# Sending the expert shares through DRAM, and doing gate, top two and shares one step ahead

## The chip, the cores and the metric

The kernel runs on one core of a Trainium2 chip. The metric is the device time of one execution in microseconds (us), lower is better. The engines go by their short names: PE is TensorE (matrix products), DVE is VectorE, ACT is ScalarE, POOL is GpSimd, SP is SyncE, which here does nothing but issue DMAs and wait.

## What is computed

A layer of a graph network over 10,000 nodes of width 512, and behind it a mixture of 8 small experts with one shared expert. The change touches the second part only:

```
gate_logits = einsum('sbd,de->sbe', x, Wg) + bg
weights, selected = top_k(gate_logits, 2)
weights = softmax(weights)
comb = einsum('sbk,sbke->sbe', weights, one_hot(selected, 8))
h = relu(einsum('sbd,edf->sbef', x, W1) + b1)          # 8 experts, f = 64
y = einsum('sbef,efd->sbed', h, W2) + b2
out = einsum('sbe,sbed->sbd', comb, y)
hs = relu(einsum('sbd,df->sbf', x, Ws1) + bs1)         # the shared expert
out = out + 1/2 * (einsum('sbf,fd->sbd', hs, Ws2) + bs2)
```

Its x is the layer-normalised row, and the result is added to the row itself. `comb` holds what is called the shares here: for each row, the weight of each of the 8 experts, six of them zero.

## The kernel before, in words

Three stages follow one another: `scan_and_edges` (to about 490 us), `combine_nodes` (to about 697 us) and `experts` (to the end). `combine_nodes` leaves in DRAM a tensor `zbuf` with what is to be added to each row of x, before a batch normalisation whose factors it finds last. It also lays out the experts' weights and a table `pick_expert`.

`experts` works on 20 groups of 512 rows (4 tiles of 128 rows; the last group has 272 rows). The first four steps and the last four are written out, the ones between run in a hardware loop of four steps a turn (`in_fours`). Each engine has its own program of steps, and semaphores tie them. The order within a step is written by hand, and each engine takes its instructions strictly in that order.

The data is kept transposed, with features on partitions and the group's 512 rows along the free axis. The product with the first weights takes 5 chunks of 128 outputs. Four hold two experts each (64 features a piece), and the fifth (`SH`) holds the gate's 8 columns and the shared expert. fp32 values are split into a high and a low part, so a chunk is 4 x 3 = 12 matmuls of 128x512 (`hidden`) and an output tile is 14 (`output`).

What belongs to group i, for the parts that the change moves:

- `SH` chunk on PE into `gate_bank` (`hidden(i, s, SH, ...)`), its eviction by ACT to `logits_T` and `shared_relu` and its split (`shared_high` on ACT, `shared_low` on DVE).
- PE turns `logits_T` into rows. DVE finds the top two of each row (`max`, `max_index`), ACT takes the exponential of their difference, and DVE works out the shares through some ten small instructions and writes their high and low parts to `comb_in`.
- PE transposes `comb_in`, and ACT evicts the result (32 partitions) to `hid_low[0:COMB, s, SH]`, where it also serves as the operand of the expert's bias.
- `spread(i, s, c)`: one matmul of 128x512 per chunk with the 0/1 table `pick_expert`, which copies the two experts' shares of chunk c over 64 partitions each, into `spread_bank`.
- `weigh(c)` on DVE multiplies the relu's result with `spread_bank`. `hidden_high` (ACT) and `hidden_low` (POOL) then split the product, and `output(i)` on PE uses it in step i+1.

Before the change all of that happens in step i itself. The layer norm of group i+2 (`add_z`, `add_shift`, `statistics` on DVE) and the transposes of group i+1 run beside it.

SP's program of step i is: load x of group i+2 (`load_x`, which waits until the buffer's earlier group i-2 is stored), load z of group i+3 (`load_z`), store group i-1 (`store`, which waits for the last of its four output tiles on DVE). All of them go out on one queue.

Of the kernel before, what the change touches and what calls it, by code (L numbers as in the profile page):

```python
# [111 lines left out]
def gnn_moe_kernel(nc, t, out):  # L112
    z = Sizes(t)
    gsum = nc.dram_tensor("gsum", [z.ZT * P, z.RW], F32, kind="Internal").ap()
    zbuf = nc.dram_tensor("zbuf", [z.NG * z.GN, z.D], F32, kind="Internal").ap()
    with ExitStack() as ctx:
# [17 lines left out]
        with ExitStack() as scope:  # L134
            experts(nc, scope, z, t, bank, ident, bn2_rows, ring, ew, zbuf, out)
# [934 lines left out]
class ExpertWeights:  # L1070
# [7 lines left out]
    def __init__(self, z, sb):  # L1078
        self.HALF, self.SH, self.CH = P // 2, z.HC, z.HC + 1
        self.COMB = 32  # L1080
        assert z.F == self.HALF and 2 * z.NE < self.COMB
        self.w_in_high, self.w_in_low = (sb(n, [P, z.DC, self.CH * P], F32R) for n in ("w_in_high", "w_in_low"))
        self.w_out_high, self.w_out_low = (sb(n, [P, self.CH, z.D], F32R) for n in ("w_out_high", "w_out_low"))
        self.b_hidden = sb("b_hidden", [P, self.CH])
        self.expert_no = sb("expert_no", [P, z.GT, z.NE])
        self.pick_expert = sb("pick_expert", [P, z.HC, P], F32R)


def combine_nodes(nc, scope, z, t, bank, ident, node_affine, attn_rows, bias_rows, bn2_rows, ring, ew, gsum, zbuf):
# [19 lines left out]
    pick = [sb(f"pick{k}", [COMB, HC, P]) for k in range(2)]  # L1109
    no_weight = sb("no_weight", [P, HC * P])  # L1110
# [164 lines left out]
    def _(pool):  # L1275
# [12 lines left out]
        nc.gpsimd.memset(pick[0][:], 1.0)  # L1288
        po.then(nc.gpsimd.memset(pick[1][:], 1.0))
        for k in range(2):  # L1290
            po.then(nc.gpsimd.affine_select(out=pick[k][:], in_=pick[k][:], compare_op=ALU.is_ge, fill=0.0,
                                            base=k * NE * F, pattern=[[P, HC], [1, P]], channel_multiplier=-F))
            last = nc.gpsimd.affine_select(out=pick[k][:], in_=pick[k][:], compare_op=ALU.is_ge, fill=0.0,
                                           base=F - 1 - k * NE * F, pattern=[[-P, HC], [-1, P]],
                                           channel_multiplier=F)
        last.then_inc(tables, 1)
# [76 lines left out]
    def _(dve):  # L1373
# [42 lines left out]
        def split_low(i):  # L1416
# [4 lines left out]
            if i == W_IN:  # L1421
                dve.wait_ge(e_loaded, 16 * LOADS)
                dve.wait_ge(tables, 4)
# [15 lines left out]
            if i == W_OUT + CH + 1:  # L1439
                nc.vector.tensor_scalar(ew.pick_expert[:].rearrange("p c m -> p (c m)"), no_weight[:], 0.0, None,  # L1440
                                        ALU.mult)
                o.then(nc.vector.tensor_copy(ew.expert_no[:], iota_i[:]))
                o.then(nc.vector.tensor_tensor(ew.pick_expert[0:COMB], pick[0][:], pick[1][:], ALU.add))
# [4 lines left out]
        nc.vector.memset(no_weight[:], 0.0)  # L1448
# [114 lines left out]
def experts(nc, scope, z, t, bank, ident, bn2_rows, ring, ew, zbuf, out):  # L1563
# [3 lines left out]
    def sem(name):  # L1567
# [6 lines left out]
    b_hidden, expert_no, pick_expert = ew.b_hidden, ew.expert_no, ew.pick_expert  # L1574
# [17 lines left out]
    logits_T = sb("logits_T", [NE, GN])  # L1592
# [5 lines left out]
    comb = sb("comb", [P, GT, NE])  # L1598
    comb_high = sb("comb_high", [P, GT, NE], F32R)
    comb_in = sb("comb_in", [P, GT, P])  # L1600
    shared_relu = sb("shared_relu", [P, GN])
# [16 lines left out]
    hidden_done, relu_ready, weights_spread, product_ready, hid_high_ready, hid_low_ready = map(  # L1618
        sem, ("hidden_done", "hidden_relu_ready", "weights_spread", "product_ready",
              "hid_high_ready", "hid_low_ready"))  # L1620
# [3 lines left out]
    gate_bank, spread_bank = bank[6], bank[7]  # L1624
# [9 lines left out]
    def _(sp):  # L1634
# [18 lines left out]

        def store(i, r):
# [23 lines left out]
    def _(pool):  # L1678
# [22 lines left out]
        def step(i, r):  # L1701
# [7 lines left out]

            if next_group(z, i, 2):  # L1710
                scale(i + 2, s)
# [10 lines left out]
    def _(act):  # L1722
# [17 lines left out]

        layernorm(0, 0, range(GT))
        for tile in range(GT):
            high(0, 0, tile)

        def step(i, r):
# [10 lines left out]
            def hidden_high(c):  # L1756
# [4 lines left out]
            act.wait_ge(gate_done, i + 1)  # L1761
            nc.scalar.activation(logits_T[:, 0:width], gate_bank[0:NE, 0:width], ACT.Identity,
                                 bias=b_hidden[0:NE, SH:CH]).then_inc(logits_ready, 1)

            wait_unless_first(act, shared_low, i)
            nc.scalar.activation(shared_relu[HALF:P, 0:width], gate_bank[HALF:P, 0:width], ACT.Relu,
                                 bias=b_hidden[HALF:P, SH:CH]).then_inc(shared_ready, 1)
            act.wait_ge(shared_ready, i + 1)
            nc.scalar.activation(hid_low[HALF:P, s, SH, 0:width], shared_relu[HALF:P, 0:width], ACT.Copy)
            nc.scalar.activation(hid_high[HALF:P, s, SH, 0:width], shared_relu[HALF:P, 0:width], ACT.Copy  # L1770
                                 ).then_inc(shared_high, 1)
# [10 lines left out]
            act.wait_ge(comb_transposed, i + 1)  # L1782
            nc.scalar.activation(hid_low[0:COMB, s, SH, 0:width], gate_bank[0:COMB, 0:width], ACT.Copy
                                 ).then_inc(comb_ready, 1)
            if more:
                high(i + 1, 1 - s, 2)
            relu(1)
# [14 lines left out]
    def _(dve):  # L1802
# [59 lines left out]

        def output(i, r, tile):
# [28 lines left out]
        normalise(1, 1, o)  # L1892
        BASE = o.n
        TOP, FINISH = 10, 2

        def step(i, r):
            s = r % 2
            width = sum(group_tiles(z, i))
            nt = len(group_tiles(z, i))
            last_group = isinstance(i, int) and i == NG - 1  # L1900
            so = Order(dve, dve_order3, BASE + (TOP + FINISH) * i - (FINISH if last_group else 0))
            more = next_group(z, i, 1)
            two_more = next_group(z, i, 2)
            later = (r + 2) % 4

            def weigh(c):

                dve.wait_ge(relu_ready, HC * i + c + 1)
                dve.wait_ge(weights_spread, HC * i + c + 1)

                wait_unless_first(dve, hid_low_ready, HC * i + c - 1)
                nc.vector.tensor_tensor(product[:, c % 2, 0:width], relu_out[:, c, 0:width],  # L1912
                                        spread_bank[:, 0:width], ALU.mult).then_inc(product_ready, 1)

            def lows(*tiles):
                if more:
                    for tile in tiles:
                        low(i + 1, 1 - s, tile)

            dve.wait_ge(shared_high, i + 1)  # L1920
            nc.vector.tensor_tensor(hid_high[0:HALF, s, SH, 0:width], shared_relu[HALF:P, 0:width],  # L1921
                                    hid_high[HALF:P, s, SH, 0:width], ALU.subtract).then_inc(shared_low, 1)
# [6 lines left out]
            for tile in range(nt):  # L1929
                last = nc.vector.max_index(top_at[:, tile, :], top[:, tile, :], logits_rows[:, tile, :])  # L1930
# [196 lines left out]
```

## Time and profile before

| | us |
|---|---|
| median of 3 runs | 1344.52 |
| lowest and highest run | 1344.38, 1348.38 |
| profiled execution, its own time | 1343.55 |
| span of that execution | 1341.6 |
| PE busy in the span | 1201.0 (90%) |
| DVE busy | 911.1 (68%) |
| ACT busy | 648.4 (48%) |
| POOL busy | 626.3 (47%) |

Busy time is the time in which an engine executes an instruction. Matmuls overlap by pipelining, so one lasts about 0.4 us by the record while the next starts 0.23 us later. The profiled execution's own time is 2 us above its span, which runs from its first instruction to its last.

### The profile page before, as it was taken

To read this page: it belongs to the slowest core of one execution; us is meant where nothing else is said; L and a number is where in the kernel's file an instruction comes from. 1 tells how busy PE (TensorE), PEld (TensorE's weight loads), DVE (VectorE), ACT (ScalarE), POOL (GpSimd) and SP (SyncE) were. 2 spreads that over 40 slices of the span, in tenths; PEclk is the share of its full clock that TensorE was granted. 3 is DMA by queue.
4 is the path that set the end of the run, shared out by engine and by line. 5 is a ranking of instruction groups with operands and counts; after the bars stand their busy time and mean duration, and the time that the engine had idled before them with its cause. 6 is when DMAs were issued, how large, how long until landed. Compare 5 with 4: busy or idle time off the path is not lost. (4 is left out here: it accounts for less than half of the span.)

```text
span 1341.6 us, 16634 instructions
## 1 busy us (share of the span) xinstructions
PE 1201.0 (90%) x5315; PEld 830.3 (62%) x5315; DVE 911.1 (68%) x2393; ACT 648.4 (48%) x1050; POOL 626.3 (47%) x509
## 2 busy tenths in 40 slices
PE   5978899999999968688854899999999999999998
PEld 1412477777788832122113788888888888888886
DVE  7576777767677627588868777776667777777632
ACT  3464656655566605577633444444444444444431
POOL 5798466767677532133243333343444333434310
PEclk9989999999999988899986999999999999999999
DMA  9999488877787649999823022223233222222111
GB/s 347 372 338 316 153 218 149 154 149 143 144 146 145 100 72 279 345 399 391 282 109 126 32 94 95 95 95 122 103 124 122 94 95 94 94 94 87 69 43 48
DMA packets 116222, 217.24 MB, mean 162 GB/s; under 512 B 14649, under 2 KB 19797, under 8 KB 116144
## 3 DMA queue, kind: packets, MB, share of 16 engines
q1 hardware_dynamic: 98224, 173.72, 37.0%
q0 software_dynamic: 17920, 42.61, 17.6%
q8 instruction: 33, 0.54, 0.2%
q14 instruction: 45, 0.37, 0.1%
HBM read 133.69 MB, written 82.62 MB: 161 GB/s over the span
## 5 line engine op out<-in xcount | busy, mean ns | idle before, releaser
L1707 POOL TENSOR_TENSOR hid_low<-work,hid_high 128x512 fp32r<-128x512 f32 (+1 forms) x80 | 108.0, 1350 | 365.8 <-ACT hid_high L1758 365.8
L468 POOL DMA_INDIRECT gsum<-arena,scatter_at x80 | 128.5, 1607 | 87.4 <-issue 87.4
L2009 PE MATMUL bank<-y_high,w_in_high 128*128 128x512 f32 (+1 forms) x400 | 160.2, 400 | 1.4 <-DVE y_low L1858 1.4
L2050 PE MATMUL bank<-w_out_high,hid_high 128*128 128x512 f32 (+1 forms) x395 | 157.5, 399 | 0.7 <-issue 0.7
L2009 PE MATMUL bank<-y_high,w_in_low 128*128 128x512 f32 (+1 forms) x400 | 156.9, 392 | 0.0
L2009 PE MATMUL bank<-y_low,w_in_high 128*128 128x512 f32 (+1 forms) x400 | 156.7, 392 | 0.0
L1008 PE MATMUL bank<-w_high,sum_high 128*128 128x512 f32 x320 | 125.4, 392 | 1.0 <-DVE w_low L826 1.0
L1008 PE MATMUL bank<-w_low,sum_high 128*128 128x512 f32 x320 | 125.6, 393 | 0.0
L1008 PE MATMUL bank<-w_high,sum_low 128*128 128x512 f32 x320 | 125.5, 392 | 0.0
L2050 PE MATMUL bank<-w_out_low,hid_high 128*128 128x512 f32 (+1 forms) x316 | 124.9, 395 | 0.0
L2050 PE MATMUL bank<-w_out_high,hid_low 128*128 128x512 f32 (+1 forms) x316 | 124.9, 395 | 0.0
L1303 POOL TENSOR_TENSOR square_sum<-square_sum,z_square 128x512 f32<-128x512 f32 x39 | 52.5, 1346 | 131.2 <-ACT z_square L1335 131.2
L1693 POOL TENSOR_TENSOR ring<-ring,bn_rows 128x512 f32<-128x512 f32 (+1 forms) x79 | 109.3, 1416 | 0.1
L1912 DVE TENSOR_TENSOR work<-work,bank 128x512 f32<-128x512 f32 (+1 forms) x80 | 53.8, 673 | 77.3 <-ACT work L1753 50.1
L990 PE MATMUL bank<-same,h_high 128*128 128x256 f32 x320 | 83.5, 297 | 23.6 <-DVE h_low L740 23.4
L871 PE MATMUL bank<-ring,node_affine 128*1 128x512 f32 (+1 forms) x158 | 75.9, 625 | 29.9 <-POOL node_affine L417 29.9
L1753 ACT ACTIVATE work<-bank,b_hidden 128x512 f32<-128x512 f32 (+1 forms) x80 | 54.0, 675 | 96.2 <-PE bank L2009 96.0
L1758 ACT ACTIVATE hid_high<-work 128x512 fp32r<-128x512 f32 (+1 forms) x80 | 49.8, 623 | 94.3 <-DVE work L1912 94.3
L492 ACT ACTIVATE h_square<-ring,node_affine 128x512 f32<-128x512 f32 (+1 forms) x79 | 59.6, 807 | 73.7 <-DVE node_affine L602 60.1
L431 POOL DMA_INDIRECT ring<-in_x,src_col x80 | 80.4, 1005 | 23.7 <-issue 20.0
L2009 PEld LDWEIGHTS bank<-y_high,w_in_high 128*128 128x128 f32 x400 | 76.3, 191 | 17.2 <-DVE y_low L1858 1.8
L2009 PEld LDWEIGHTS bank<-y_high,w_in_low 128*128 128x128 f32 x400 | 76.0, 190 | 16.9
(274 smaller groups left out, 2767.5 us busy)
## 6 DMA issues: line engine op xcount, KB each, us to landing
ring<-in_x SPq DMA_DIRECT2D x55, 1024.0 KB, 10.3
gsum<-zeros SPq DMA_DIRECT2D x20, 1056.0 KB, 13.7
sum_in<-gsum SPq DMA_DIRECT2D x19, 1056.0 KB, 8.6
out<-ring SPq DMA_DIRECT2D x19, 1024.0 KB, 4.3
ring<-zbuf SPq DMA_DIRECT2D x17, 1024.0 KB, 7.7
zbuf<-ring SPq DMA_DIRECT2D x15, 1024.0 KB, 6.7
dst_row<-in_dst SPq DMA_DIRECT2D x39, 128.0 KB, 4.3
zbuf<-z_late SPq DMA_DIRECT2D x2, 1024.0 KB, 11.9
```

What stands on the lines that cost most here:

```text
L431: nc.gpsimd.indirect_dma_start(edge_x[:, j % RING, b, :], None, x[:, :], bass.IndirectOffsetOnAxis(ap=src_col[:, 2 * j + b:2 * j + b + 1], ...
L468: nc.gpsimd.indirect_dma_start(gsum[:, :], bass.IndirectOffsetOnAxis(ap=scatter_at[:, j % 4, b:b + 1], axis=0), rows_out[:, j % 4, b, :], ...
L492: nc.scalar.activation(h_square[0:n, square_slot(J, k), :], node_x[0:n, slot[J], k, :], ACT.Square, bias=node_affine[0:n, a, 1:2], scale=n ...
L871: last = nc.tensor.matmul(x_bank[0:1, :], node_affine[0:n, a, 0:1], node_x[0:n, slot[J], k, :], start=(a == 0), stop=(a == z.FULL), skip_g ...
L990: last = nc.tensor.matmul(bank[2 * s + half][:, c % 2 * EDGES:(c % 2 + 1) * EDGES], part[:, s, a, c * P:(c + 1) * P], same[:, j % 3, a, :] ...
L1008: last = nc.tensor.matmul(bank[4 + 2 * s + b][:], m[:, s, k, at], w[:, k, :], start=(k == 0 and m is sum_high and w is w_high), stop=(k == ...
L1693: nc.gpsimd.tensor_tensor(z_in[0:n, s, tile, :], z_in[0:n, s, tile, :], bn2_rows[0:n, 0, :], ALU.mult).then_inc(scaled, 1)
L1707: nc.gpsimd.tensor_tensor(hid_low[:, s, c, 0:width], product[:, c % 2, 0:width], hid_high[:, s, c, 0:width], ALU.subtract).then_inc(hid_lo ...
L1753: nc.scalar.activation(relu_out[:, c, 0:width], hid_bank[c % 2][:, 0:width], ACT.Relu, bias=b_hidden[:, c:c + 1]).then_inc(relu_ready, 1)
L1912: nc.vector.tensor_tensor(product[:, c % 2, 0:width], relu_out[:, c, 0:width], spread_bank[:, 0:width], ALU.mult).then_inc(product_ready, 1)
L2009: last = nc.tensor.matmul(psum[:, 0:width], w[:, k, c * P:(c + 1) * P], m[:, s, k, 0:width], start=(k == 0 and m is y_high and w is w_in_h ...
L2050: last = nc.tensor.matmul(out_bank[tile % 2][0:n, :], m[:, s, k, at], w[:, k, :], start=(k == SH and m is hid_high), stop=(k == order[-1] ...
```

## The change

For each group, the shares no longer reach the 128 partitions through four matmuls. ACT evicts them a second time, to `comb_T` (8 partitions). SP stores these 8 rows (16 KB) to a DRAM tensor `shares`, waits for that, and loads them back with two DMAs that repeat each row over 64 partitions, 512 KB each, into `share`. `weigh` multiplies with `share`, which lies in SBUF, where `spread_bank` lay in PSUM.

The `SH` chunk, its eviction, the logits' transposes, the top two, the exponential and the shares of group i+1 now run in step i. For group 0 they run ahead of step 0. On PE the `SH` chunk of the next group stands behind output tile 2, the logits' transposes behind chunk 2, and the transposes of `comb_in` right behind chunk 0 and the first y transposes.

On SP, the store of the shares and its two loads stand between `load_x(i+2)` and `load_z(i+3)`. POOL waits for the shares of group i before it scales z of group i+2. The table `pick_expert` and what builds it in `combine_nodes` go away (5 of POOL's instructions with `memset` and `affine_select`, and 3 on DVE, with one `memset`).

```diff
+        def spread_shares(i, s):
+            width = sum(group_tiles(z, i))
+            sp.wait_ge(comb_ready, i + 1)
+            sp.dma_start(shares[s, :, 0:width], comb_T[:, 0:width]).then_inc(share_saved, 16)
+            wait_unless_first(sp, product_ready, HC * i)
+            sp.wait_ge(share_saved, 16 * i + 16)
+            for e in range(2):
+                sp.dma_start(share[e * HALF:(e + 1) * HALF, :, 0:width],
+                             shares[s].rearrange("(c e) n -> e c n", e=2)[e, :, 0:width].partition_broadcast(HALF)
+                             ).then_inc(share_loaded, 16)
...
             if next_group(z, i, 2):
                 load_x(i + 2, (r + 2) % 4)
+            spread_shares(i, r % 2)
             if next_group(z, i, 3):
                 load_z(i + 3, (r + 1) % 2)
...
+            pool.wait_ge(comb_in_ready, i + 1)
             if next_group(z, i, 2):
                 scale(i + 2, s)
```

ACT's step (its first two lines hold the added eviction):

```diff
-            act.wait_ge(gap_ready, i + 1)
-            nc.scalar.activation(ratio[:, 0:nt], gap[:, 0:nt], ACT.Exp).then_inc(ratio_ready, 1)
+            act.wait_ge(comb_transposed, i + 1)
+            wait_unless_first(act, share_saved, 16 * i)
+            nc.scalar.activation(comb_T[:, 0:width], gate_bank[EXACT:EXACT + NE, 0:width], ACT.Copy
+                                 ).then_inc(comb_ready, 1)
+            nc.scalar.activation(hid_low[0:COMB, s, SH, 0:width], gate_bank[0:COMB, 0:width], ACT.Copy)
             if more:
                 layernorm(i + 1, (r + 1) % 4, (2, 3))
...
             relu(1)
             hidden_high(0)
+            hidden_high(1)
             if more:
-                high(i + 1, 1 - s, 3)
+                gate_and_shared(i + 1, 1 - s)
             relu(2)
-            hidden_high(1)
+            if more:
+                ratios(i + 1)
             hidden_high(2)
+            if more:
+                shared_parts(i + 1, 1 - s)
```

DVE's wait in `weigh`, and PE's step:

```diff
-                dve.wait_ge(weights_spread, HC * i + c + 1)
+                dve.wait_ge(share_loaded, 32 * i + 32)
...
-            pe.wait_ge(y_low_ready, count_of(i, len(tiles)))
-            hidden(i, s, SH, gate_bank, gate_done)
             expert_chunk(i, s, 0)
...
-            transposes(2)
+            output(i - 1, 1 - s, 0)
+            transposes(2, 3)
+            output(i - 1, 1 - s, 1)
             expert_chunk(i, s, 1)
-            spread(i, s, 0)
             output(i - 1, 1 - s, 2)
-            transposes(3)
+            if more:
+                gate_and_shared(i + 1, 1 - s)
             expert_chunk(i, s, 2)
-            spread(i, s, 1)
+            if more:
+                logits_to_rows(i + 1)
             output(i - 1, 1 - s, 3)
-            spread(i, s, 2)
             expert_chunk(i, s, 3)
-            spread(i, s, 3)
```

How the instructions stand in a row, at three places. First SP, steps 1 to 3 of the expert stage, before: `ring<-zbuf` is the load of z, `ring<-in_x` that of x, `out<-ring` the store of a group; in brackets what the DMA waits for.

```order
L1640 DMA ring<-in_x 128x4x512
L1650 DMA ring<-zbuf 128x4x512 [waits x_z_added]
L1658 DMA out<-ring 128x4x512 [waits out_ready]
L1640 DMA ring<-in_x 128x4x512 [waits saved0]
L1650 DMA ring<-zbuf 128x4x512 [waits x_z_added]
```

The same place on SP now, `shares<-of_expert` being the store of the shares and `share<-shares` the two loads that repeat them:

```order
L1628 DMA ring<-in_x 128x4x512
L1646 DMA shares<-of_expert 8x512 [waits comb_ready]
L1651 DMA share<-shares 64x4x512 [waits share_saved,product_ready]
L1651 DMA share<-shares 64x4x512
L1638 DMA ring<-zbuf 128x4x512 [waits x_z_added]
L1659 DMA out<-ring 128x4x512 [waits out_ready]
L1628 DMA ring<-in_x 128x4x512 [waits saved0]
L1646 DMA shares<-of_expert 8x512 [waits comb_ready]
```

Three DMAs and two waits have come between the load of x and the load of z, and the load of x stays first, behind the store of two groups earlier.

Second place, DVE from the first product with the shares (`work<-work,...`) on, step 1, before. `ring<-ring,bn_rows` is `add_shift`, `ring<-ring,bank` an output tile, `y_low` a split of y:

```order
L1912 TENSOR_TENSOR work<-work,bank 128x512
L1858 TENSOR_TENSOR y_low<-bank,y_high 128x4x128
L1824 TENSOR_TENSOR ring<-ring,bn_rows 128x512 x2
L1869 TENSOR_TENSOR ring<-ring,bank 128x512
L1858 TENSOR_TENSOR y_low<-bank,y_high 128x4x128
L1824 TENSOR_TENSOR ring<-ring,bn_rows 128x512
L1832 BN_STATS ln_stats<-ring 128x6 x2
L1912 TENSOR_TENSOR work<-work,bank 128x512
```

The same place now:

```order
L1981 TENSOR_TENSOR work<-work,share 128x512
L1846 TENSOR_TENSOR ring<-ring,bn_rows 128x512 x2
L1981 TENSOR_TENSOR work<-work,share 128x512
L1846 TENSOR_TENSOR ring<-ring,bn_rows 128x512
L1854 BN_STATS ln_stats<-ring 128x6 x2
L1897 TENSOR_TENSOR ring<-ring,bank 128x512
L1846 TENSOR_TENSOR ring<-ring,bn_rows 128x512
L1854 BN_STATS ln_stats<-ring 128x6 x2
```

The splits of y have gone ahead of the first product, and the second product has moved up to three instructions behind the first.

Third place, the end of DVE's step 1, before: from the end of the statistics (`ln_mv`, `ln_rstd`) to the last product.

```order
L1839 BN_AGGR ln_mv<-ln_stats 128x2 x4
L1842 TENSOR_SCALAR ln_rstd<-ln_mv 128x4
L1869 TENSOR_TENSOR ring<-ring,bank 128x512
L1912 TENSOR_TENSOR work<-work,bank 128x512
L1849 SCALAR_TENSOR_TENSOR ln_shift<-ln_mv,ln_rstd 128x4
L1912 TENSOR_TENSOR work<-work,bank 128x512
```

The same place now, in two pieces with the small instructions on the shares between them:

```order
L1861 BN_AGGR ln_mv<-ln_stats 128x2 x4
L1864 TENSOR_SCALAR ln_rstd<-ln_mv 128x4
L1926 MAX top<-bank 128x8 x4
L1929 MAX_INDEX top_at<-top,bank 128x8 x4
L1931 TENSOR_TENSOR gap<-top 128x4
L1871 SCALAR_TENSOR_TENSOR ln_shift<-ln_mv,ln_rstd 128x4
L1981 TENSOR_TENSOR work<-work,share 128x512
L1937 CAST top_no<-top_at 128x32
L1939 TENSOR_TENSOR chosen<-expert_no,top_no 128x32 x2
```

```order
L1954 CAST comb_in<-comb_high 128x4x8
L1955 TENSOR_TENSOR comb_in<-comb_in,comb_high 128x4x8
L1897 TENSOR_TENSOR ring<-ring,bank 128x512
L1888 TENSOR_TENSOR hid_high<-shared_relu,hid_high 64x512
L1981 TENSOR_TENSOR work<-work,share 128x512
```

The last output tile of the group (`ring<-ring,bank`), for which SP's store waits, now stands behind the top two and all of the shares of the next group.

## Rows read from the trace of the kernel before

**Rows 1.** The page's first lines: span, and PE's busy time.

```profile
span 1341.6 us, 16634 instructions
PE 1201.0 (90%) x5315; PEld 830.3 (62%) x5315; DVE 911.1 (68%) x2393; ACT 648.4 (48%) x1050; POOL 626.3 (47%) x509
```

**Rows 2.** Busy time by stretch, one middle step: us, engines, granted clock, DMA.

```profile
998.60:1029.20 30.60, 30.60 (x146) 24.87 (x145) 21.55 (x57) 13.51 (x24) 12.06 (x10) 1.00 0.28 103
```

**Rows 3.** Chain that ended last, in order of time: start, us, what.

```profile
754.67 5.58 PE bank L2009 x24
...
999.20 5.58 PE bank L2009 x24
...
1005.12 1.02 PE bank L2000 x8
1006.14 6.53 PE bank L2050 x28
...
1274.30 5.58 PE bank L2009 x24
```

**Rows 4.** Timeline of PE around a spread: start, us, line, operation.

```profile
1016.17 0.39 PE L2025 MATMUL bank<-hid_low,pick_expert 128*128 128x512 f32 x1
1016.40 0.39 PE L2050 MATMUL bank<-w_out_high,hid_high 128*128 128x512 f32 x1
```

**Rows 5.** Timeline of SP's DMA issues: a store, the load behind it.

```profile
996.87 0.40 SPq L1658 DMA_DIRECT2D out<-ring  x1
1001.23 0.37 SPq L1640 DMA_DIRECT2D ring<-in_x  x1
```

**Rows 6.** DMA issues of two middle steps: count, KB each, us to landing.

```profile
ring<-in_x SPq DMA_DIRECT2D x2, 1024.0 KB, 5.4
...
out<-ring SPq DMA_DIRECT2D x2, 1024.0 KB, 4.3
```

**Rows 7.** DMA issues near 1245 us, where a half group is loaded.

```profile
ring<-in_x SPq DMA_DIRECT2D x1, 512.0 KB, 3.4
ring<-in_x SPq DMA_DIRECT2D x1, 32.0 KB, 3.3
```

**Rows 8.** The page's DMA issues: the smallest store of the run.

```profile
out<-ring SPq DMA_DIRECT2D x1, 32.0 KB, 2.6
```

**Rows 9.** Timeline of DVE in one middle step.

```profile
1036.23 0.38 DVE L1927 MAX8 top<-bank 128x8 f32<-128x8 f32 x4
...
1037.41 0.18 DVE L1934 CAST top_no<-top_at 128x32 f32<-128x32 uint32 x1
...
1040.48 0.68 DVE L1858 TENSOR_TENSOR y_low<-bank,y_high 128x512 fp32r<-128x512 f32 x1
...
1047.33 0.69 DVE L1912 TENSOR_TENSOR work<-work,bank 128x512 f32<-128x512 f32 x1 [0.96 <-PE bank L2025]
...
1048.53 2.40 DVE L1824 TENSOR_TENSOR ring<-ring,bn_rows 128x512 f32<-128x512 f32 x2
...
1055.13 1.28 DVE L1832 BATCH_NORM_STATS2 ln_stats<-ring 128x6 f32<-128x512 f32 x2
...
1057.13 0.69 DVE L1869 TENSOR_TENSOR ring<-ring,bank 128x512 f32<-128x512 f32 x1
```

**Rows 10.** Timeline of POOL in the same step.

```profile
1048.76 1.63 POOL L1707 TENSOR_TENSOR hid_low<-work,hid_high 128x512 fp32r<-128x512 f32 x1 [10.01 <-ACT hid_high L1758]
```

**Rows 11.** Timeline of ACT: an eviction in step 0, and the shared expert's.

```profile
738.81 0.59 ACT L1783 ACTIVATE hid_low<-bank 32x512 fp32r<-32x512 f32 x1 [2.35 <-PE bank L2085]
...
1033.31 0.69 ACT L1766 ACTIVATE shared_relu<-bank,b_hidden 64x512 f32<-64x512 f32 x1
```

**Rows 12.** Timeline of PE in step 0: a wait of the last stage's start.

```profile
750.73 0.50 PE L2025 MATMUL bank<-hid_low,pick_expert 128*128 128x512 f32 x1 [3.28 <-DVE work L1912]
```

**Rows 13.** Chain that ended last: its one wait near the end.

```profile
1326.67 0.70 issue
```

**Rows 14.** Timeline of DVE in the second stage: the table that is dropped.

```profile
656.53 0.41 DVE L1440 TENSOR_SCALAR pick_expert<-no_weight 128x512 fp32r<-128x512 f32 x1
```

More of the change, by code:

```diff
@@ L1560, in in_fours, with experts @@
         step(i, i % 4)
-def experts(nc, scope, z, t, bank, ident, bn2_rows, ring, ew, zbuf, out):
+def experts(nc, scope, z, t, bank, ident, bn2_rows, ring, ew, zbuf, shares, out):
     def sb(name, shape, dt=F32):
@@ L1891, in _, with best_two @@
             low(0, 0, tile)
[L1892 to L1898, printed above, removed]
-            nt = len(group_tiles(z, i))
[L1900 to L1908, printed above, removed]
-                dve.wait_ge(weights_spread, HC * i + c + 1)
[L1911 to L1922, printed above, removed]
+        def best_two(i, so):
+            nt = len(group_tiles(z, i))
             in_register(dve, i + 1)
@@ L1930, in step, with shares_of @@
                 last = nc.vector.max_index(top_at[:, tile, :], top[:, tile, :], logits_rows[:, tile, :])
+            so.count(last)
             nc.vector.tensor_tensor(gap[:, 0:nt], top[:, 0:nt, 1:2], top[:, 0:nt, 0:1], ALU.subtract
                                     ).then_inc(gap_ready, 1)
-            so.then(last)
+        def shares_of(i, so):
+            nt = len(group_tiles(z, i))
+            so.wait()
             so.then(nc.vector.tensor_copy(top_no[:, 0:nt], top_at[:, 0:nt]))
@@ L1953, in step, with weigh, lows @@
                                     ALU.subtract).then_inc(comb_in_ready, 1)
-            assert so.n == TOP, so.n
-            lows(0)
+        normalise(1, 1, o)
+        shared_rest(0, 0)
+        best_two(0, o)
+        shares_of(0, o)
+        BASE = o.n
+        TOP, FINISH = 10, 2
+        def step(i, r):
+            s = r % 2
+            width = sum(group_tiles(z, i))
+            nt = len(group_tiles(z, i))
+            last_group = isinstance(i, int) and i == NG - 1
+            so = Order(dve, dve_order3, BASE + (TOP + FINISH) * i)
+            more = next_group(z, i, 1)
+            two_more = next_group(z, i, 2)
+            later = (r + 2) % 4
+            def weigh(c):
+                dve.wait_ge(relu_ready, HC * i + c + 1)
+                dve.wait_ge(share_loaded, 32 * i + 32)
+                wait_unless_first(dve, hid_low_ready, HC * i + c - 1)
+                nc.vector.tensor_tensor(product[:, c % 2, 0:width], relu_out[:, c, 0:width],
+                                        share[:, c, 0:width], ALU.mult).then_inc(product_ready, 1)
+            def lows(*tiles):
+                if more:
+                    for tile in tiles:
+                        low(i + 1, 1 - s, tile)
+            lows(0, 1)
             output(i - 1, (r - 1) % 4, 0)
-            lows(1)
+            lows(2, 3)
             output(i - 1, (r - 1) % 4, 1)
@@ L1966, in step @@
                 add_shift(i + 2, later, 1)
-            output(i - 1, (r - 1) % 4, 2)
-            lows(3)
+            weigh(1)
             if two_more:
@@ L1972, in step @@
                 last = statistics(i + 2, later, 1) or last
-            weigh(1)
+            output(i - 1, (r - 1) % 4, 2)
             if two_more:
@@ L1978, in step @@
                 finish_statistics(i + 2, so, last)
-            output(i - 1, (r - 1) % 4, 3)
-            weigh(2)
+            if more:
+                best_two(i + 1, so)
             if two_more:
                 shift(i + 2)
-                assert so.n == TOP + FINISH, so.n
+            weigh(2)
+            if more:
+                shares_of(i + 1, so)
+                assert so.n == TOP + (FINISH if two_more else 0), so.n
+            output(i - 1, (r - 1) % 4, 3)
+            if more:
+                shared_rest(i + 1, 1 - s)
             weigh(3)
@@ L2012, in hidden, with gate_and_shared, logits_to_rows @@
             last.then_inc(done, 1)
+        def gate_and_shared(i, s):
+            pe.wait_ge(y_low_ready, count_of(i, len(group_tiles(z, i))))
+            hidden(i, s, SH, gate_bank, gate_done)
+        def logits_to_rows(i):
+            in_register(pe, i + 1)
+            pe.wait_ge(consts3, 1)
+            pe.wait_ge(logits_ready, i + 1)
+            pe.wait_ge(shared_ready, i + 1)
+            for tile, n in enumerate(group_tiles(z, i)):
+                last = nc.tensor.transpose(logits_rows[0:n, tile, :], logits_T[:, tile * P:tile * P + n],
+                                           ident[0:NE, 0:NE])
+            last.then_inc(logits_back, 1)
         def expert_chunk(i, s, c):
@@ L2066, in transposes @@
                         y_transposes(i + 1, tile)
[L2068 to L2069 removed]
             expert_chunk(i, s, 0)
+            transposes(0, 1)
             in_register(pe, i + 1)
             pe.wait_ge(consts3, 1)
[L2074 to L2082 removed]
             pe.wait_ge(comb_in_ready, i + 1)
```

101 lines of the change are left out of this document (45 added, 56 removed).

## The prediction

> **What bounds the kernel now.** I read the page first, then the busy time by stretch, then the chain that ended last. PE is busy for 1201 of 1341.6 us [rows 1]. From about 755 us on, a stretch of one step shows PE busy for all of its 30.60 us at full granted clock, DVE for 21.6, ACT for 13.5 and POOL for 12.1 [rows 2]. The chain there is PE's own, piece after piece, with nothing else in it. The first chunk pair of step 1 starts at 754.67 and that of step 18 at 1274.30 [rows 3]: 17 steps in 519.6, so a step takes 30.57 us. It is PE work and no wait. So removed PE work counts in full, as long as nothing else becomes later than PE.
>
> **What goes.** A spread is one matmul, and the next starts 0.23 behind it [rows 4]. Four a step make 0.93, which would leave a step of 29.64. Everything else that PE does stays, in another order. The table in the second stage (0.41 for the first of three DVE instructions [rows 14], about 1.2 for all) saves at most that; other waits there take some of it, so I count 0.5. POOL's part is ahead of work that waits for loads, and counts nothing.
>
> **What comes.** ACT gets one more eviction of about 0.6 [rows 11], on an engine idle for half the step: nothing. The gate chunk and the top two only move by a step. What decides is the way of the shares. I count time T from the start of chunk 0 on PE. A chunk takes 2.8 (half of 5.58), an output tile 3.27 (half of 6.53), eight transposes 1.0 [rows 3]. PE's new order gives: chunk 0 to 2.8, y and comb_in transposes to 4.2, tile 0, transposes, tile 1 to 11.7, chunk 1 to 14.5, tile 2 to 17.8, the gate chunk of the next group to 20.6, chunk 2 to 23.4. Then PE needs the logits.
>
> ACT evicts the logits only behind hidden_high(1), which needs weigh(1), which needs the shares. If these land at T = L, then weigh(0) and two add_shifts take 1.8 at 0.6 each (two statistics take 1.28, the second starting 0.6 behind the first [rows 9]). In that time hidden_low(0) comes up on POOL: 1.43 behind the start of weigh(0) in the trace, where it makes the two add_shifts last 2.40 in place of 1.2 [rows 9, 10]. So weigh(1) starts at L+3.1, ACT's copy ends at L+4.5, and the two evictions (0.69 each, [rows 11]) at L+5.9. PE waits if L is above 23.4 - 6.0 = 17.4.
>
> That weigh(1) is held up too follows from its new operand. The trace shows the lock for add_shift, which reads two SBUF operands, while the products of before read one from PSUM. The Trainium skill (SBUF — State Buffer, "Who interferes with whom") has the same: a VectorE instruction with two SBUF inputs contends with a GpSimd one that reads SBUF, one with a single SBUF input does not. Without that the next line would be 1.3 shorter.
>
> Now L, which I find as a loop that closes over two steps of SP's program. The shares' store is queued behind the load of x, that load behind the store of a group, and that store behind output tile 3 on DVE, which now stands behind all of the next group's shares:
>
> - DVE from weigh(0) to the end of tile 3: weigh(0) and two add_shifts 1.8, POOL's turn 1.3, weigh(1) and add_shift 1.2, two statistics 1.2, tile 2 and add_shift 1.2, statistics with their end 2.0 (1055.13 to 1057.13), top two 1.2 (1036.23 to 1037.41), shift and weigh(2) 0.75, the shares 3.1 (1037.41 to 1040.48, with POOL's turn in it), tile 3 0.7 [rows 9]. Sum 14.4.
> - to the issue of the store 0.2 (tile 3 of an earlier step ends at 1057.13 + 0.69 - 2 x 30.57 = 996.68, the issue is at 996.87), and 4.36 from there to the load of x [rows 5, 9], which waits for the store's 4.3 [rows 6].
> - x lands after 5.4 [rows 6]. The shares' store is issued by then, behind it on the same queue. The near row is a 32 KB load issued 0.4 behind one of 512 KB: they landed after 3.3 and 3.4, so the small one is 0.3 later [rows 7]. I take 5.7. The lower bound is a store that passes x: 0.4 and 2.6 [rows 8], 3.0.
> - the two loads of 512 KB. Lower bound 5.4, one load of the same 1024 KB [rows 6]. Upper bound from the rows of direct loads is one after the other, 2 x 3.4 = 6.8 [rows 7]. No row shows a load that repeats rows over 64 partitions. I take 6.8, since each is a DMA of 512 KB of its own to half of the partitions.
> - three wake-ups of 0.1.
>
> Together 14.4 + 0.2 + 4.4 + 5.7 + 6.8 + 0.3 = 31.8. If that is more than PE's 29.64, it sets the step: 1.2 above today's 30.57, not 0.93 below. PE then waits some 2.2 a step for the logits.
>
> **The sum.** Step 0: the eviction of comb_in's transposes is at 738.8 [rows 11] and stays about there. Store 2.6, loads 6.8, then 6.0 to the logits gives 754.4 with wake-ups, and the transposes and chunk 3 bring 757.5. Today chunk 0 of step 1 starts at 754.67 + 2.8 = 757.5: no change (PE's wait of 3.28 there [rows 12] is replaced by one for the DMAs). Step 1: the shares of group 1 are late, PE waits 1.1: +0.2. Step 2: still ahead of the loop, -0.9. Step 3: +0.7. Steps 4 to 16: 13 x 1.2 = +15.6. Step 17 loads a half group of x, 2.0 faster: -0.7. Step 18 has no load of x ahead: -0.9. End: four short spreads 0.5, the wait of 0.70 [rows 13] and the logits' part done earlier: -1.9. Second stage -0.5. Sum +11.6. The profiled execution took 1343.55, so 1355.2; the median lies 1.0 higher, so **1356**.
>
> **The rivals.**
> - *Fast loads.* The two halves flow like one load of 1024 KB, 5.4. For it: the same bytes in the same 2 KB pieces. The loop is 30.4. Start -1.3, step 1 +0.2, three steps -0.9, twelve -0.2, two -0.9, end -1.9, second stage -0.5: -10.4, 1334 on the median's scale.
> - *No loop.* The shares' store passes the load of x (3.0 for 5.7), or POOL's turns fall beside instructions that don't need its port (up to 2.4 off the 14.4). Either with fast loads brings the loop under 29.64. Then 16 steps at -0.93, start, end and second stage -3.7 and step 1 +0.2: -18.4 to -19, 1325 to 1326. Against it: the 0.3 of [rows 7].
> - *Half speed*, the mechanism that ends clearly slower. A load to 64 partitions moves at half the rate, and the second waits for the first. From [rows 6, 7] 512 KB more cost 5.4 - 3.4 = 2.0 at full rate, so 4.0 each and 1.4 fixed: 9.4. The loop is 34.4, so 2.6 more on 14 steps and the start: 1395. It decides from loads of 5.6 on (loop over 30.57).
>   The Trainium skill (SBUF — State Buffer, "Door 1: The DMA port swizzle") says that 64 partitions reach only 8 of the 16 DMA ports, with 196 against 328 GB/s for 1 MiB, and under "Can I just issue two DMAs to hit both halves?" that such a pair serializes. By its figures 1 MiB takes 2.2 longer than a full one, so 7.6 here as an estimate, and the time would be some 1368.
> - *Not what it says.* PE isn't the bound, so the spreads were free. [Rows 2] speak against it.
>
> **How the numbers follow.** Forecast case (loads between 5.9 and 7.8) 0.45, with its own range 1344 to 1368. Fast loads 0.22, no loop 0.20, half speed 0.09, the rest (a lock or wait that I don't see) 0.04. About 0.3%, 4 us, is what a measurement can tell from no change. Faster: no loop and nearly all of fast loads, 0.40. Same: the low edge of the forecast case, 0.10. Slower 0.50. The range is 1324 to 1368: it reaches over the fast cases, and leaves out half speed and little else.
>
> **What would show it.** Right: in the chain of waits PE's pieces are broken once a step by DVE, ACT and DMA, PE waits about 2 us ahead of the logits' transposes, the step is 31 to 32.5. SP's waits show the load of x still behind the store by 4.4, and the shares' store lands just behind x. POOL's turn shows in weigh(1). The prediction is wrong if the step is 29.6 and PE has no wait, if the loads of 512 KB land within 5.5 of the first issue, or if the shares' store lands in 3 us with x in flight.

## The result, and the profile after

The changed kernel takes 1361.97 us (median of 4, 1359.05 to 1362.73) against 1345.26 us for the kernel before: a ratio of 1.0115 with a 95% interval of 1.0098 to 1.0133. It is 16.7 us slower. The profiled execution took 1359.05 us, and its span is 1357.3, 15.7 more than before.

The page of the changed kernel, against [rows 1]: PE has 7 us less to do and fills less of the span.

```profile
span 1357.3 us, 16613 instructions
...
PE 1193.7 (88%) x5235; PEld 821.6 (61%) x5235; DVE 908.2 (67%) x2390; ACT 658.4 (49%) x1070; POOL 613.4 (45%) x503
```

Busy time by stretch, first one middle step (against [rows 2]), then 100 us: PE is idle for 2.46 of 31.71 us, where before it had no gap, and its granted clock is below full in this stretch.

```profile
998.60:1030.31 31.71, 29.25 (x134) 23.86 (x133) 21.37 (x57) 14.02 (x23) 11.48 (x9) 0.95 0.44 133
1000.00:1100.00 100.00, 94.92 (x433) 76.72 (x431) 68.98 (x178) 44.15 (x73) 36.91 (x29) 0.97 0.43 131
```

SP's DMA issues in the changed kernel (against [rows 5]), from one store to the next. These rows show the loop: the load of x behind the store, the shares' store behind x, the shares' loads behind their store. From the first store shown to the last there are 13 periods in 414.83 us, 31.91 each; one of them is 34.00, and the other twelve average 31.74.

```profile
820.26 0.39 SPq L1659 DMA_DIRECT2D out<-ring  x1
...
1014.05 0.40 SPq L1659 DMA_DIRECT2D out<-ring  x1
1018.43 0.38 SPq L1628 DMA_DIRECT2D ring<-in_x  x1
1018.86 0.40 SPq L1646 DMA_DIRECT2D shares<-of_expert  x1
1023.56 1.24 SPq L1651 DMA_DIRECT2D share<-shares  x2
1025.10 0.38 SPq L1638 DMA_DIRECT2D ring<-zbuf  x1
1045.48 0.40 SPq L1659 DMA_DIRECT2D out<-ring  x1
...
1235.09 0.40 SPq L1659 DMA_DIRECT2D out<-ring  x1
```

The chain that ended last, in the same step, against the all-PE chain of [rows 3]. Three DMAs in a row stand in it, and then DVE's whole way from weigh(0) (L1981) to output tile 3 (L1897). PE has no part in it in this step.

```profile
1014.05 4.36 DMA out<-ring
...
1018.86 4.69 DMA shares<-of_expert
...
1024.19 6.95 DMA share<-shares
...
1031.25 0.16 DVE work L1981
...
1044.70 0.61 DVE ring L1897
```

DVE and POOL in that step (against [rows 9, 10]): weigh(0) waits for the loads, weigh(1) takes 1.78 for 0.69 while POOL's hidden_low(0) runs, and two small instructions take 1.28 for 0.29 while POOL's third one (from 1042.38) runs.

```profile
1031.25 0.69 DVE L1981 TENSOR_TENSOR work<-work,share 128x512 f32<-128x512 f32 x1 [3.21 <-DMA share<-shares]
...
1033.07 1.78 DVE L1981 TENSOR_TENSOR work<-work,share 128x512 f32<-128x512 f32 x1
...
1042.58 1.28 DVE L1948 TENSOR_TENSOR chosen<-chosen,weight 128x32 f32<-128x32 f32 x2
...
1044.62 0.68 DVE L1897 TENSOR_TENSOR ring<-ring,bank 128x512 f32<-128x512 f32 x1
```

```profile
1032.69 1.61 POOL L1709 TENSOR_TENSOR hid_low<-work,hid_high 128x512 fp32r<-128x512 f32 x1 [10.37 <-ACT hid_high L1787]
...
1042.38 1.33 POOL L1709 TENSOR_TENSOR hid_low<-work,hid_high 128x512 fp32r<-128x512 f32 x1 [1.58 <-ACT hid_high L1787]
```

The waits between 850 and 1250 us (total, times, longest) name both ends: DVE waits for the shares, and PE (L2062, the logits' transposes) for what ACT evicts behind hidden_high(1).

```profile
DVE work L1981 <- DMA share<-shares: 50.4, 12, 5.7
...
PEld bank L2062 <- issue: 22.2, 12, 3.4
...
PE bank L2062 <- ACT shared_relu L1751: 17.3, 12, 3.0
```

### The profile page after: what moved, and what is told of

Same layout as the page of the kernel before. It is cut to its first block and busy times, and to the rows that moved or that the text cites. A ratio compares the mean times of both kernels' runs of the same rounds, so it can differ in the third digit from the quotient of the medians.

```text
span 1357.3 us, 16613 instructions
## 1 busy us (share of the span) xinstructions
PE 1193.7 (88%) x5235; PEld 821.6 (61%) x5235; DVE 908.2 (67%) x2390; ACT 658.4 (49%) x1070; POOL 613.4 (45%) x503
## 5 line engine op out<-in xcount | busy, mean ns | idle before, releaser
L2093 PE MATMUL bank<-w_out_high,hid_high 128*128 128x512 f32 (+1 forms) x395 | 162.9, 412 | 0.0
L1981 DVE TENSOR_TENSOR work<-work,share 128x512 f32<-128x512 f32 (+1 forms) x80 | 74.0, 926 | 75.4 <-DMA share<-shares 55.4
L1897 DVE TENSOR_TENSOR ring<-ring,bank 128x512 f32<-128x512 f32 (+1 forms) x79 | 53.8, 681 | 75.8 <-PE bank L2093 75.8
L1695 POOL TENSOR_TENSOR ring<-ring,bn_rows 128x512 f32<-128x512 f32 (+1 forms) x79 | 100.4, 1305 | 4.3 <-DVE comb_in L1955 4.3
L1880 DVE TENSOR_TENSOR y_low<-bank,y_high 128x512 fp32r<-128x512 f32 (+1 forms) x79 | 51.9, 683 | 56.0 <-ACT y_high L1740 49.1
```

Of the source, the lines that this page charges most:

```text
L1695: nc.gpsimd.tensor_tensor(z_in[0:n, s, tile, :], z_in[0:n, s, tile, :], bn2_rows[0:n, 0, :], ALU.mult).then_inc(scaled, 1)
L1897: nc.vector.tensor_tensor(rows[r][0:n, tile, :], rows[r][0:n, tile, :], out_bank[tile % 2][0:n, :], ALU.add).then_inc(out_ready, 1)
L2093: last = nc.tensor.matmul(out_bank[tile % 2][0:n, :], m[:, s, k, at], w[:, k, :], start=(k == SH and m is hid_high), stop=(k == order[-1] ...
```

## The experiments

All eight kernels were timed beside the kernel before on the same chip, the first four in one session (1348.83 us for the kernel before) and the others in a second (1347.34). Ratios are to the kernel before of the same session.

**1. Output tile 3 out of the loop.** On DVE alone, one tile goes ahead of the next group's shares; this cuts the link between a group's shares and the store that the load of x waits for.

```
             weigh(2)
+            output(i - 1, (r - 1) % 4, 3)
             if more:
                 shares_of(i + 1, so)
                 ...
-            output(i - 1, (r - 1) % 4, 3)
```

> The changed kernel with one instruction moved: DVE adds output tile 3 of the group before right behind the third product, ahead of the small instructions on the next group's shares (3.0 us there). Theory (the loop sets the step: shares' loads, DVE to tile 3, store of the group, load of x, shares' store behind it, measured 31.7 us a step): the loop becomes 31.7 - 3.0 = 28.7, below PE's own 29.64, so PE has no wait in the middle and the step is 29.6 to 29.8; 1362 falls by 17 x 2 = 34 to about 1328 (1324 to 1332). Rival (PE waits because the loads of the shares take 7.5 us, wherever the store stands): the shares would still land behind T = 17.4, the step stays near 31.7, 1358 to 1364.

Measured: 1328.61 us, ratio 0.9858 (0.9831 to 0.9885). Its stretch of 100 us, and two stores of SP, 29.51 apart, with what lies between:

```profile
1000.00:1100.00 100.00, 100.00 (x481) 81.91 (x480) 67.78 (x181) 48.09 (x79) 40.78 (x32) 1.00 0.49 145
```

```profile
995.95 0.40 SPq L1659 DMA_DIRECT2D out<-ring  x1
1000.33 0.38 SPq L1628 DMA_DIRECT2D ring<-in_x  x1
1003.07 0.30 SPq L1646 DMA_DIRECT2D shares<-of_expert  x1
1005.20 1.24 SPq L1651 DMA_DIRECT2D share<-shares  x2
...
1025.46 0.40 SPq L1659 DMA_DIRECT2D out<-ring  x1
```

PE is the bound again, with a step 1.06 below the 30.57 of before. Of the 14 periods in the middle ten lie between 29.35 and 29.66, and four between 29.98 and 30.56, so that they average 29.73. In each of these four the second of the shares' loads landed late, 8.1 to 9.3 behind its issue where 6.8 to 7.0 is usual. Three more landed late (7.9 to 8.5) in periods of 29.35 to 29.50, so a late load need not lengthen its period. Why they are late is open. Nothing of the change is undone here: the same DMAs run, the lock on weigh(1) stays. So, with the shares' way through DRAM as it is, the loss came from where the store's last tile stands, and the saved spreads are worth what the prediction gave them.

**2. Both loads over all 128 partitions.** The same bytes in the same two DMAs, but each DMA brings two chunks for all partitions instead of four chunks for half of them. Every chunk then has the first of its experts' shares on all partitions, so that part of the output is another.

```
-sp.dma_start(share[e * HALF:(e + 1) * HALF, :, 0:width],
-             shares[s].rearrange("(c e) n -> e c n", e=2)[e, :, 0:width].partition_broadcast(HALF)
+sp.dma_start(share[:, 2 * e:2 * e + 2, 0:width],
+             shares[s].rearrange("(c e) n -> e c n", e=2)[0, 2 * e:2 * e + 2, 0:width]
+             .partition_broadcast(P)
```

> The changed kernel with the two loads of the shares (512 KB each) cut another way: each writes two of the four chunks to all 128 partitions, not four chunks to 64 partitions. Every chunk then holds the shares of its first expert on all partitions, so the output is another. Bytes, pieces of 2 KB and the number of DMAs are the same. Theory (a load to 64 partitions runs at a lower rate, and the second waits for the first): from the first issue to the last landing 7.5 us become 5.3 to 5.7, the loop 29.6 to 29.9, the time 1327 to 1335. Rival (reading the same 16 KB of DRAM 64 times over is what is slow, or the two issues and their fixed cost): stays at 7.0 to 7.6, the time 1356 to 1363.

Measured: 1338.09 us, ratio 0.9927 (0.9901 to 0.9952). The loads are issued at 1012.39 and weigh(0) starts 6.29 later (6.40 on average over 12 steps), where the changed kernel takes 7.69 (1023.56 to 1031.25; 7.65 on average, from 7.45 to 7.83, without the one period of 34.00). 13 periods of SP make 30.25 each, 1.5 less: 1.25 by the loads, and 0.2 because the loads are issued 5.16 behind x on average instead of 5.33.

```profile
820.70 0.38 SPq L1660 DMA_DIRECT2D out<-ring  x1
...
1012.39 0.87 SPq L1651 DMA_DIRECT2D share<-shares  x2
...
1213.97 0.38 SPq L1660 DMA_DIRECT2D out<-ring  x1
```

```profile
1018.68 0.69 DVE L1982 TENSOR_TENSOR work<-work,share 128x512 f32<-128x512 f32 x1 [2.48 <-DMA share<-shares]
```

The loads' share of the loop is real, and 1.25 of it is the price of filling half of the partitions at a time. Of that, 0.2 is SP's time for issuing the first of the two (the second is issued 0.41 behind it, in the changed kernel 0.63); the rest is in the DMAs. Both ranges of the expectation were missed: the loads take 6.4 where 5.3 to 5.7 was given, and the time is 3 us above 1335.

In the step before the last, no load of x or z is under way beside the pair. There it takes 5.42 over all partitions, as much as one plain load of the same size (5.4, [rows 6]), and 7.48 in two halves. First this experiment, then the changed kernel:

```profile
1280.16 0.87 SPq L1651 DMA_DIRECT2D share<-shares  x2
...
1285.58 0.69 DVE L1982 TENSOR_TENSOR work<-work,share 128x512 f32<-128x512 f32 x1 [0.25 <-DMA share<-shares]
```

```profile
1302.71 1.24 SPq L1651 DMA_DIRECT2D share<-shares  x2
...
1310.19 1.29 DVE L1981 TENSOR_TENSOR work<-work,share 128x512 f32<-128x512 f32 x2 [2.30 <-DMA share<-shares]
```

So the halves by themselves cost 2.06. In the middle steps, where the load of z is issued right behind the pair, the pair over all partitions loses 1.0 and the halves lose 0.2, and 1.25 of the difference is left. That it is the load of z that takes the 1.0 is likely, but no run left that load out alone.

**3. The shares' store on ACT's queue.** It no longer stands behind the load of x: in the step shown ACT issues it at 1012.41, 0.28 ahead of x.

```
 act: nc.scalar.activation(hid_low[0:COMB, s, SH, 0:width], gate_bank[0:COMB, 0:width], ACT.Copy)
+act.wait_ge(comb_ready, i + 1)
+act.dma_start(shares[s, :, 0:width], comb_T[:, 0:width]).then_inc(share_saved, 16)
 sp:
-sp.wait_ge(comb_ready, i + 1)
-sp.dma_start(shares[s, :, 0:width], comb_T[:, 0:width]).then_inc(share_saved, 16)
```

> The changed kernel with the shares' store (16 KB) issued by ACT on its own queue right behind the eviction, not by SP behind the load of x; the two loads stay on SP behind the load of x. Theory (the store's 5.1 us are the queue of the load of x in front of it): it lands about 2.6 us after its issue, before x lands, the loads are issued 3 to 5 us earlier but lie behind x in SP's queue, so they end some 1.5 to 3 us earlier; the loop falls to 29 to 30.2, the time to 1326 to 1342. Rival (the 5.1 us are what a small store to DRAM costs while loads run): still 5 us, the step as it was or worse by ACT's issue, 1357 to 1366.

Measured: 1345.03 us, ratio 0.9975 (0.9961 to 0.9989), above the range given. SP's issues behind one store, and weigh(0):

```profile
1008.29 0.40 SPq L1656 DMA_DIRECT2D out<-ring  x1
1012.69 0.37 SPq L1628 DMA_DIRECT2D ring<-in_x  x1
1013.90 1.25 SPq L1648 DMA_DIRECT2D share<-shares  x2
```

```profile
1025.02 0.69 DVE L1980 TENSOR_TENSOR work<-work,share 128x512 f32<-128x512 f32 x1 [2.50 <-DMA share<-shares]
```

The loads are issued 1.2 behind x (5.3 in the changed kernel, on average), so 4.1 was to be had. But x is still in flight, and they take 10.6 on average to weigh(0) for 7.65 (11.12 in the rows shown): 3.0 is given back. 13 periods of SP (824.61 to 1222.49) make 30.61 each, 1.1 less than 31.74. The store lands early, but most of that is lost while x's 1024 KB and these 1024 KB move at once. A store of the shares on SP's own queue ahead of the load of x was not tried.

**4. The new order with the spreads left on PE.** Gate, top two and shares are done a step ahead as in the change, but the shares stay on the chip and the four spreads a step are back.

```
-            spread_shares(i, r % 2)                       # SP
+            spread(i, s, 0)                               # PE, behind chunk 1
+            spread(i, s, 1)                               # PE, behind output tile 2
...
-                dve.wait_ge(share_loaded, 32 * i + 32)
+                dve.wait_ge(weights_spread, HC * i + c + 1)
```

> One part of the change alone: gate, top two and shares a step ahead, POOL's wait and the new order on all engines, but the shares still spread by four matmuls on PE (spread 0 behind chunk 1, 1 behind tile 2, 2 behind the logits, 3 behind chunk 3), no DMA of shares and no second eviction. Theory: PE is the bound again, 30.6 a step as before the change, start and end gain 1 to 3 us: 1339 to 1344. Rival (the new order itself makes PE wait, since ACT's logits stand behind the second product): the step above 31, 1352 or more.

Measured: 1341.7 us, ratio 0.9938 (0.9915 to 0.996), PE without a gap. 13 periods of SP are 30.40 each:

```profile
820.21 0.38 SPq L1661 DMA_DIRECT2D out<-ring  x1
...
1215.41 0.40 SPq L1661 DMA_DIRECT2D out<-ring  x1
```

Moving the work by a step costs nothing by itself, and gains 0.17 a step besides what it saves at the start and the end. Tile 3 stands behind the shares here as well, and it does no harm, since no DMA of the shares closes the loop. The way through DRAM is what makes the place of tile 3 matter.

**5. A dose.** Three fills of an unused PSUM bank in DVE's program, all between weigh(0) and output tile 3.

```
+            if two_more:
+                nc.vector.memset(bank[7][:, 0:GN], 0.0)
             output(i - 1, (r - 1) % 4, 2)
...
+            if two_more:
+                nc.vector.memset(bank[7][:, 0:GN], 0.0)
             if more:
                 shares_of(i + 1, so)
...
+            if two_more:
+                nc.vector.memset(bank[7][:, 0:GN], 0.0)
             output(i - 1, (r - 1) % 4, 3)
```

> The changed kernel with three fills of an unused PSUM bank (128x512) added to DVE's program in each step that has a group two ahead: one before output tile 2, one before the shares of the next group, one before output tile 3. A fill of this shape takes 0.485 us, so DVE's way from weigh(0) to tile 3 grows by 1.46. Theory (the loop over SP's program sets the step, with no slack in it): the step goes from 31.71 to 33.2, and 15 such steps give 1384 us (1380 to 1387; 1.026 to 1.032 of the kernel before). Rival (DVE is busy for only 67% and only feeds PE, which takes some of it up): half of that or less, 1362 to 1373 us.

Measured: 1388.81 us, ratio 1.0306 (1.028 to 1.0331). 13 periods are 33.55 each, 1.8 above the changed kernel's 31.74.

```profile
826.51 0.39 SPq L1659 DMA_DIRECT2D out<-ring  x1
...
1262.61 0.40 SPq L1659 DMA_DIRECT2D out<-ring  x1
```

```profile
1016.20 1.27 DVE L1854 BATCH_NORM_STATS2 ln_stats<-ring 128x6 f32<-128x512 f32 x2
1017.58 0.48 DVE L2006 MEMSET bank<- 128x512 f32 x1
1017.98 0.67 DVE L1897 TENSOR_TENSOR ring<-ring,bank 128x512 f32<-128x512 f32 x1
```

The statistics start 1.78 ahead of output tile 2 here. In the changed kernel, without the fill, it is 1.20 (1035.37 to 1036.57), so this fill costs 0.58 in place and not the 0.485 that it is busy for. On average DVE's way from weigh(0) to the end of tile 3 is 15.99, and 14.09 in the changed kernel: 1.9 more. The step grew by 1.8, nearly all of it: the loop has hardly any slack, though DVE is idle for a third of the time. The time lies 2 us above the range given, since a fill was put at 0.485.

**6. What a spread is worth.** The kernel before, with one spread a step instead of four. All chunks are weighted with the shares of chunk 0's experts, so that part of the output is another.

```
             for c in 0..3: spread(i, s, c)
+            if c:
+                return
...
-                dve.wait_ge(weights_spread, HC * i + c + 1)
+                dve.wait_ge(weights_spread, i + 1)
```

> The kernel before with one spread a step in place of four; all four chunks are weighted with the shares of chunk 0's experts, so this part of the output is another. Theory (PE is the bound of the kernel before, and a spread costs its 0.23): three spreads are 0.70 a step, 19 full steps 13 us, so 1333 to 1336 us, 0.989 to 0.992. Rival (spreads are taken up by other waits): 1343 to 1349 us, within 0.3% of the kernel before.

Measured: 1334.28 us, ratio 0.9902 (0.9874 to 0.9929). The loads of x give the step: 119.55 for four, so 29.89.

```profile
939.64 0.37 SPq L1640 DMA_DIRECT2D ring<-in_x  x1
...
1059.19 0.37 SPq L1640 DMA_DIRECT2D ring<-in_x  x1
```

30.57 - 29.89 = 0.68 for three spreads, where [rows 4] gave 0.69.

**7 and 8. The combination.** Tile 3 early once more, and together with the loads to all partitions (with the output of experiment 2).

> Output tile 3 on DVE right behind weigh(2), as in the first experiment, and both share loads to all 128 partitions, as in the second; each chunk then has the first expert's shares on all partitions, so this part of the output is another. Theory (with the tile early, PE is the bound again and the loads lie in slack): within 3 us of the version with the tile alone, 1325 to 1330 us, 0.984 to 0.987. Rival (the loads still cost something there, by the waits of up to 3.0 us of weigh(0) on them): 1.4 us a step less in the loop shows as 1310 to 1322 us.

> The version with output tile 3 early once more, for a narrower interval and to stand beside the one with loads to all partitions: 1326 to 1332 us, 0.984 to 0.989, with the step at 29.5 and PE busy throughout.

Measured: 1324.52 us, ratio 0.9834 (0.9811 to 0.9857) with the faster loads, and 1326.62 us, ratio 0.9844 (0.9822 to 0.9866) without. The intervals overlap. The first lies just below the range given for it (1325 to 1330), the second within its own. The periods of SP are 29.51 in both, over 14 of them, and without the slips of the first experiment. Of the second:

```profile
816.51 0.39 SPq L1659 DMA_DIRECT2D out<-ring  x1
...
1229.69 0.39 SPq L1659 DMA_DIRECT2D out<-ring  x1
```

Once the loop is cut, 1.25 us less in it is worth nothing in a step. The version with tile 3 early computes all of the output and beats both kernels: by 1.6% the one before (0.9844), and the changed one by 2.7% (0.9844 / 1.0115).

## Why the prediction came out as it did

The forecast was 1356, the median is 1362. The mechanism is the one that was forecast: the loop over SP's program sets the step, and PE waits for the logits. Its terms, in the period from the store at 1014.05 to that at 1045.48:

| term | forecast | measured | from |
|---|---|---|---|
| DVE, weigh(0) to the end of tile 3 | 14.4 | 14.05 | 1031.25 to 1044.62 + 0.68 |
| to the issue of the store | 0.2 | 0.18 | to 1045.48 |
| store to load of x | 4.4 | 4.38 | 1014.05 to 1018.43 |
| load of x to the loads of the shares | 5.7 | 5.13 (5.3 on average) | to 1023.56 |
| the two loads, to weigh(0) | 6.8 | 7.69 (7.65 on average) | to 1031.25 |
| wake-ups | 0.3 | within the others | |
| sum | 31.8 | 31.43; 31.74 on average | |

- **The spreads.** Worth 0.23 each (experiment 6), and PE's own step without them is 29.5 where 29.64 was forecast (experiment 1).
- **The loads were mis-sized**, and they are the step that failed: 7.7 lies above the upper bound of 6.8 that the prediction took from direct loads one after the other. What a 512 KB load to 64 partitions costs was in no row: the 3.4 of [rows 7] is a load to all 128. With nothing else under way the pair takes 7.48 in halves and 5.42 over all partitions (experiment 2), so the halves are what was priced too low. That the sum was close all the same is chance in part: the two other long terms, the shares' store and DVE, were put 0.4 and 0.35 too large.
  The estimate for this pair by the Trainium skill (SBUF — State Buffer, "Door 1: The DMA port swizzle") was 7.6, and the trace agrees in the total. The 2.2 that the prediction worked out from its rates, for half against all partitions, is 2.06 here where nothing else is under way, and 1.25 in the middle steps. The time of 1368 that follows from it came out 6 above the measured one, mainly because the other two terms were too large. The half-speed rival that was read from rows (9.4) is excluded.
- **The shares' store waits for x's transfer**, as forecast, but lands with x and not 0.3 behind it: the loads that wait for it are issued 5.13 after x, and x itself takes 5.1 here. The loads follow 4.70 behind their store (1018.86 to 1023.56). In experiment 1 the store is issued 2.7 behind x, since the shares are ready only then, and the loads follow after 2.13 (1003.07 to 1005.20). So 2.6 of the 4.70 is x, still in flight ahead of it. On ACT's queue, issued 0.28 ahead of x, the store lands after 1.48, but the loads then pay (experiment 3), so the rival "no loop" could not come about that way. It came about by the place of tile 3, at 1326.62 and 1328.61 where the rival's price was 1325 to 1326.
- **POOL's turns** stand where they were put: weigh(1) 1.78 for 0.69, and a second turn within the shares (1.28 for 0.29).
  The rule cited for the first, from the Trainium skill (SBUF — State Buffer, "Who interferes with whom"), agrees with these rows: weigh(1) now reads two SBUF operands and is held.
- **PE's waits**: 22.2 + 17.3 in 12 steps are 3.3 a step, not 2.2. The window shows 2.46 of idle time. The waits hold time that PE's queue spends elsewhere, so the window is the better measure.

Where the 15.7 of the span went, against the prediction's 11.6. Three rows of PE's timeline in the changed kernel (chunk 0 of step 1, and comb_in's transposes in steps 3 and 18):

```profile
757.60 0.40 PE L2047 MATMUL bank<-y_high,w_in_high 128*128 128x512 f32 x1
...
821.82 0.60 PE L2117 MATMUL bank<-ident,comb_in 128*128 128x128 f32 x4
...
1299.57 0.60 PE L2117 MATMUL bank<-ident,comb_in 128*128 128x128 f32 x4
```

Those of step 1 start at 761.27, and chunk 0 of step 18 at 1295.89.

| part | forecast | measured |
|---|---|---|
| up to chunk 0 of step 1 | -0.5 | +0.1 (757.60 against 754.67 + 2.79) |
| steps 1 and 2 | -0.7 | -0.6 (60.55 against 61.14) |
| steps 3 to 17 | +15.6 | +19.2 (477.75 against 15 x 30.57) |
| step 18 and the end | -2.8 | -3.1 (61.41 against 64.51) |
| sum | +11.6 | +15.6 |

Steps 3 to 17 hold nearly all of the miss. Of its 3.6, 2.3 are one period of 34.0 in which the loads of the shares landed after 9.50 instead of some 7.0. It stands so in the chain that ended last:

```profile
893.95 9.50 DMA share<-shares
```

It stands once in this profile. Late ones stand in that of experiment 1 as well (7.9 to 9.3, seven of them), and two of 7.7 and 8.2 in that of experiment 8, where no period shows them. Their cause is open. The rest is rounding in the step (31.8 less 30.57 was taken as 1.2) and single periods. The saving of 0.5 in the second stage can't be read off: with the same code for that stage the first transposes of `experts` start at 715.92 in this profile and at 720.40 in that of experiment 3, a spread of 4.5.

The range of 1324 to 1368 holds the result. On the other side, the chances gave 0.40 to "faster", mostly by cases in which the loop is short. The case of fast loads failed by a size alone: a loop below 30.57, thus 1.2 less, would have turned the sign, and experiment 2 gets there with a loop 1.5 shorter, 1.25 of it off the loads (0.9927).

## What to carry to other kernels

An engine that issues DMAs in order and waits for results turns its program into a chain, store to load to store, and a value sent through it must make it around once a step. Add up that whole way, from the last instruction that the store waits for, before taking work off the bounding engine, and keep the instruction that releases the store ahead of all work for the next group. A small store costs what is in flight ahead of it on its queue, and moving it to another queue gains little if the load that waits for it then shares the rate with the large one: 1.1 of 4.1 here. Price a load that fills half of the partitions from one that does: the same bytes took 7.48 here in two halves and 5.42 over all partitions.

## What the runs showed of the hardware beyond that

- Two loads of 512 KB that repeat rows over 64 partitions each took 7.65 from issue to use, two over 128 partitions 6.4, with the same bytes and the load of z issued right behind them. Without any other load it was 7.48 and 5.42. Issuing the pair keeps SP busy for 1.24 and 0.87.
- x's 1024 KB and the shares' 1024 KB, issued 1.2 apart, took 11.9 on average from the issue of x to the use of the shares (12 steps of experiment 3). With the shares' store between them and the loads 5.3 behind x it was 13.0 (11 steps of the changed kernel). Letting them flow together saved 1.1.
- PE's clock shows in the gaps' wake. Over 100 us with a gap a step the granted clock was 0.97, over the same stretch without gaps 1.00 (experiment 1). Right behind a wait of 2.58 that ended at 752.91 it was 0.60 on average over 3.70, between its two levels (1.2 and 2.4 GHz): most of the first matmuls there followed one another at 0.43, those from 756.44 on at 0.23. From the changed kernel, busy time by stretch:

```profile
753.30:757.00 3.70, 3.70 (x12) 2.97 (x12) 3.40 (x23) 0.38 (x2) 1.01 (x1) 0.60 0.02 7
```

- A DVE fill that is busy for 0.485 added 0.58 between its neighbours where it was read (experiment 5).
